# Unread products on TensorE in the prologue and the last recurrence, and masks put several times in the local attention

## What was changed

Eight unread products of 256 columns go into the prologue: one behind the beta product, three behind the values, four behind the transposes of `prep_bb`. They write a half bank that the first pair uses later. In the last recurrence, one unread product of 64 columns ends each of the four rounds `s` = 3 to 6. In each attention layer the mask of tile 0 is put a second time behind the transposes of tile 0, and the mask of tile 1 four times in a row where it was put once. A mask product overwrites its bank with the same numbers, so a repeated one changes nothing.

```diff
@@ -782,10 +782,13 @@
             for c in range(NC):
                 mm = nc.tensor.matmul(beta_bank[:, c * H:(c + 1) * H], hT[:, 0, tile(c)], beta_w[:, :], start=True, stop=True)
             mm.then_inc(beta_mm, 1)
+            keep_busy(xo[:, 0, :], T // 2)
             prep_ssq(0)
             pe.wait_ge(wts["v_in"], 16 * wts["v_loads"])
             prep_v(0)
+            keep_busy(xo[:, 0, :], T // 2, 3)
             prep_bb(0)
+            keep_busy(xo[:, 0, :], T // 2, 4)
 
             pe.wait_ge(wts["m_in"], 16 * wts["m_loads"])
             for b in range(HP):
@@ -828,6 +831,8 @@
                 if s > 2:
                     last_query(s - 1)
                 last_read(s)
+                if 2 < s < NS - 1:
+                    keep_busy(lv[:, 1, :], Q)
             turn_y(LP)
             last_new(NS - 1)
             last_add(NS - 2)
@@ -1723,7 +1728,7 @@
                         mm = nc.tensor.transpose(pb[:, 2 * c + 1, tile(m)], kn[:, c, m * P:(m + 1) * P], ident[:, :])
                     mm.then_inc(turn_mm.sem, 1)
 
-                def put_mask(layer, c):
+                def put_mask(layer, c, times=1):
 
                     if c == 0:
                         pe.wait_ge(v_copy.sem, at(v_copy, layer, 2))
@@ -1731,7 +1736,7 @@
                             pe.wait_ge(padded.sem, 1)
                     else:
                         pe.wait_ge(qkT_copy.sem, at(qkT_copy, layer, 2 * c))
-                    for e in range(2):
+                    for e in (0, 1) * times:
                         nc.tensor.matmul(pb[:, S[c] + e, :], ones[:, :], view(flags, min(c, 1) * C, [[0, AP2], [1, C]]),
                                          start=True, stop=True)
 
@@ -1853,10 +1858,11 @@
                     put_mask(layer, 0)
                     turn_q(layer, 0)
                     turn_k(layer, 0)
+                    put_mask(layer, 0)
                     turn_q(layer, 1)
                     turn_k(layer, 1)
                     score(layer, 0)
-                    put_mask(layer, 1)
+                    put_mask(layer, 1, 4)
                     turn_q(layer, 2)
                     score(layer, 1)
                     turn_k(layer, 2)
```

## The program it belongs to

```python
# delta layer: 16 heads, key and value width 64, one step for each token
q, k = q / (norm(q) + EPS), k / (norm(k) + EPS)
alpha, beta = sigmoid(h @ alpha_w + alpha_b), sigmoid(h @ beta_w + beta_b)
def step(s, inp):
    qt, kt, vt, at, bt = inp
    s = s * at[..., None]
    u = einsum('bhd,bhdv->bhv', kt, s)
    s = s + bt[..., None, None] * (kt[..., None] * (vt - u)[..., None, :])
    return s, einsum('bhdv,bhd->bhv', s, qt)
# ... output norm, gate, out_w, feed-forward, all with residuals

# local attention (8 heads, width 64, window 64), twice
sim = einsum('bhwid,bhwjd->bhwij', bq, bk)           # own window and the one before
mask = (i < j) | (i > j + WINDOW) | (j == -1)
attn = softmax(where(mask, -finfo.max, sim))
out = einsum('bhwij,bhwjd->bhwid', attn, bv)
# ... x + out @ wo, then a layer norm and a gated feed-forward part
```

## Where the time went without the edit

| what | value |
|---|---|
| time, median of 3 runs | 401.66 us (400.38 to 410.86) |
| the profiled execution: its time, the span of its slowest core (core 4) | 401.98 us, 400.2 us |
| PE, VectorE, ScalarE, GpSimd busy | 360.0, 266.4, 166.6, 157.2 us |
| chain that ended last, by engine | PE 20%, DVE 8%, ACT 1%, issue 1% |

### Profiler output for the unedited kernel

One profiled execution on the slowest core, in us unless ns is written; L12 is line 12 of the kernel. 1 busy time (PEld: TensorE's weight loads), 2 busy tenths in 40 slices (PEclk: granted clock), 3 DMA queues, 4 the chain that ended last, 5 costly groups with the idle time before them and its releaser, 6 DMA issues. The chain is left out here.

```text
span 400.2 us, 15401 instructions; the slowest of 8 cores (394.2 to 400.2 us)
## 1 busy us (share of the span) xinstructions
PE 360.0 (90%) x6658; PEld 283.3 (71%) x6658; DVE 266.4 (67%) x575; ACT 166.6 (42%) x346; POOL 157.2 (39%) x229
## 2 busy tenths in 40 slices
PE   4969999999999999999999999989997789987895
PEld 4647878878779778779679678755855676556663
DVE  4367776985985976977977876543349563495633
ACT  4714335245244243353343234221433574545752
POOL 0638584293393683674565555002002100021020
PEclk9959999999999999999999999969899899998999
DMA  6600220011120131000000000000001010010100
GB/s 159 191 1 10 57 69 10 25 34 42 29 85 22 29 83 38 17 8 3 2 3 7 2 3 3 3 2 2 0 0 28 2 27 2 2 27 2 29 0 21
DMA packets 9591, 10.78 MB, mean 27 GB/s; under 512 B 1290, under 2 KB 7348, under 8 KB 9524
## 3 DMA queue, kind: packets, MB, share of 16 engines
q1 hardware_dynamic: 9524, 9.79, 9.2%
HBM read 8.53 MB, written 0.20 MB: 22 GB/s over the span
## 5 line engine op out<-in xcount | busy, mean ns | idle before, releaser
L479 PE MATMUL b_wk<-b_td,b_em 64*64 64x64 f32 x1280 | 46.7, 220 | 4.2 <-DVE b_em L1035 3.8
L860 ACT ACTIVATE b_ysb<-b_wk 128x512 f32<-128x512 f32 x40 | 23.9, 597 | 58.5 <-PE b_wk L479 58.4
L479 PEld LDWEIGHTS b_wk<-b_td,b_em 64*64 64x64 f32 x1280 | 41.6, 135 | 7.2 <-DVE b_em L1035 6.0
L1312 POOL TENSOR_TENSOR b_mt<-b_mt,b_em 128x192 f32<-128x192 f32 x48 | 40.1, 835 | 15.0 <-DVE b_em L1035 14.8
L462 PE MATMUL b_lv<-b_kq,b_kr 64*64 64x64 f32 x1536 | 37.1, 227 | 2.5 <-issue 1.9
L1326 POOL TENSOR_TENSOR b_kr<-b_kr,b_tot 128x256 f32<-128x256 f32 x40 | 26.9, 672 | 31.3 <-PE b_lv L462 31.3
L496 PE MATMUL b_wk<-b_ysb,b_tT 64*64 64x64 f32 x1024 | 38.2, 221 | 0.1
L2161 POOL TENSOR_TENSOR d_qx<-d_qx,d_qc 128x512 f32<-128x512 f32 x6 | 7.6, 1273 | 76.6 <-DVE d_qx L2005 76.6
L462 PEld LDWEIGHTS b_lv<-b_kq,b_kr 64*64 64x64 f32 x1536 | 30.5, 136 | 8.3 <-issue 5.0
L496 PEld LDWEIGHTS b_wk<-b_ysb,b_tT 64*64 64x64 f32 x1024 | 33.8, 134 | 2.1 <-ACT b_ysb L860 1.0
L1035 DVE TENSOR_TENSOR b_em<-b_lv,w_masks 128x512 f32<-128x512 f32 x48 | 32.5, 676 | 2.8 <-PE b_lv L462 2.6
(11 more groups left out here) (314 smaller groups left out, 847.9 us busy)
## 6 DMA issues: line engine op xcount, KB each, us to landing
w_wqkv<-in_wqkv_dram SPq DMA_DIRECT2D x6, 256.0 KB
d_vs<-d_vs SPq DMA_DIRECT2D x8, 130.0 KB, 2.4
w_ff<-in_ff_w_dram SPq DMA_DIRECT2D x3, 256.0 KB, 2.7
w_w<-in_w_dram SPq DMA_DIRECT2D x4, 170.5 KB
w_wv<-in_v_w_dram SPq DMA_DIRECT2D x1, 512.0 KB, 6.8
w_wo<-in_out_w_dram SPq DMA_DIRECT2D x1, 512.0 KB, 11.3
w_awo<-in_wo_dram SPq DMA_DIRECT2D x2, 256.0 KB
w_wqka<-in_k_w_dram SPq DMA_DIRECT2D x1, 448.0 KB, 6.7
```

The lines of the kernel that those rows point to most:

```text
L479: mm = nc.tensor.matmul(wk[r, h, cols(c)], em[r, e_slot(l, h), cols(c)], td[b % 2][r, h, cols(c)], start=True, stop=True)
L860: nc.scalar.activation(ysb[:, :, :], wk[:, :, 0:TC], ACT.Copy).then_inc(y_copy.sem, 1)
L1312: nc.gpsimd.tensor_tensor(v, v, halves(em, (e_slot(l, 0) + 1) * TC + Q, n, True, TC - Q, [2 * TC, 2]), ALU.add).then_inc(mt_up.sem, 1)
```

## Measured

Run time went down by 0.78%.

The changed kernel takes 398.92 us, against 402.5 us for the kernel before in the same comparison (medians of six executions each). Two executions of each were in a slower state (408 to 411 us), and the ratio leaves them out. It is 0.9922, with a 95% interval of 0.9898 to 0.9945: faster by 0.8%. The profiled execution took 398.91 us, with a span of 397.1 us on its slowest core. Their ratios are to those times, and durations ahead of 285 us or on cores at 1.00 are set beside those above. The whole change was not run on these two chips.

What follows compares the result with a forecast made beforehand. Only the granted clock could pay, on the chain where TensorE and VectorE alternate. Gains in attention, prologue and recurrence left spans of 395.8 us (core 7) and 395.6 (core 4); with 1.8 us above the span, 397.2 us expected, range 394.4 to 401.0.

Steps and rivals of the forecast that it cites:

- rounded up: Whole kernel: 1.8 us above the span, rounded up since one of eight cores may still fall, giving 397.2 us.
- the added products cost nothing where TensorE waits: Attention: eight mask products take at most 2.4 us and fit into the 2.9 us from 311.61 to 314.49.
- The attention's gain: Both attention layers: if the masks hold the clock, six of eight cores gain 1.5 to 3 us.
- The prologue: Prologue, where all cores fall to half clock: 0.5 to 0.9 us gained if three products hold the clock.
- The recurrence: Last recurrence: only core 4 falls, gaining at most about 2 us; half counted, as four 64-column products are little.
- the sum for the slowest core: Span after gains: core 7, 399.0 - 2.6 - 0.6 = 395.8 us; core 4, 400.2 - 3.0 - 0.6 - 1.0 = 395.6.
- The strongest way to slower: Attention: clock falls anyway, mask products run at half, 1.9 us late per layer, about 405 us; chance of slower 0.03.

## Looking back

### Why the prediction was right, and which terms were off

The prediction was 397.2 us, in a range of 394.4 to 401.0; measured were 398.92. Its own sum comes to 397.6: 395.8 us of span on core 7, and the 1.8 us by which the time stood above the span. The 397.2 that it calls rounded up lies below that.

**Main cause.** The kernel became faster by 0.8% because the repeated masks hold TensorE's clock in the local attention. While VectorE works between the maximum of tile 0 and the rotated queries of tile 2, TensorE had nothing to do for 2.27 us, and on six of eight cores its clock then fell to 0.50 (1.2 GHz) just as it had to turn the queries and compute scores on the path that sets the end. With the change it stays at 1.00, and that stretch takes 12.6 us on every core and in both layers, in place of 14.1 to 14.2 on those that fell. On two chips where the kernel before took 412.5 and 412.7 us, the ratio to it with the masks taken out of the changed kernel was 0.9991 (0.9965 to 1.0016), while the mask of tile 1 put four times, with nothing else changed, gave 0.9939 (0.9917 to 0.9961). The repeated masks of both tiles without the other products gave 0.996 there, from too few executions for an interval; three of eight cores fell in the recurrence in the one that was profiled, and one of them was the slowest. The cause is the clock and not the masks as such: cores that held the clock without them took as little time as cores with them (12.6 us on cores 0 and 3 before the change). The Trainium skill's page "TensorE: Matmul & The Clock Gate", in Part 1, says that the throttled state is the default and that activity releases it; the trace agrees, with 0.50 in the products behind the idle wait and 1.00 when the repeated masks fill most of it.

**That the added products cost nothing where TensorE waits** held in the attention. The eight mask products took 1.90 us, where at most 2.4 had been counted, and 0.98 us of waiting for VectorE was left behind them. At full clock no other stretch of the attention changed by more than 0.1 us.

**The attention's gain, counted at 2.6 us on core 7 and 3.0 on core 4,** came out at 3.1 and 3.2 us (14.1 to 14.2 before and 12.6 after, in both layers). It was worked out from the queries' products, 2.05 us for tile 1 at full clock and 3.66 for tile 2. The prediction reads the first row as holding the end of the keys too; it is the queries' sixteen products alone, so the comparison is of like with like.

**The prologue, counted at 0.5 to 0.9 us if the clock holds,** gave 0.9 us (13.4 to 12.5). It held on 28 of the 32 cores that were profiled with these products; on the other four the clock still fell to 0.50 and the stretch took 13.7 us, 0.3 more than without the products. That the products cost time of their own where the clock falls all the same was not in the sum.

**The recurrence was undersized.** The prediction took half of 2 us on core 4, on the ground that four products of 64 columns are little; core 4 gained 2.3 us there. None of 24 cores with them fell, and 9 of 40 without them did, in five kernels. A core that falls takes 14.6 us against 12.3, and the products cost the others 0.1. The time of the whole kernel shows little of it: the changed kernel without them had a ratio of 0.993 (0.9896 to 0.9964), since it counts only where the falling core is also the slowest. With the masks repeated that was so: in all three profiled executions that had repeated masks and lacked these products, the longest core had fallen in the recurrence, and stood 0.6 to 2.0 us above the longest that had not.

**The step that failed** is the sum for the slowest core, 395.8 us on core 7, which measured 397.1. The named terms came or were exceeded (3.1 us for 2.6 in the attention, 0.9 for 0.6 in the prologue), but 1.6 us was given back among the eight pairs of heads (224.8 to 226.4 us), which the prediction took as unchanged, and 0.5 us in smaller changes elsewhere. That the two errors partly cancel is luck. In the second pair TensorE waited 1.1 us ahead of one product for nothing that the profile names. This wait at this product showed on 14 of 32 cores in the four kernels that have the prologue's products (0.2 to 1.1 us) and on none of 32 in the four that lack them; these have such waits behind the prologue at other products, on seven cores, of 0.2 to 0.9 us. In the four kernels with the products, the 14 cores that waited took 225.9 us on average for the pairs, the other 18 took 225.0. So the wait takes back part of what the prologue gains: its products alone made a ratio of 0.9993 (0.9973 to 1.0012).

The traces tie the wait to the loading of instructions. Each core's queue q8, which the profile calls "instruction", moves 53 packets of 16 KB. On all 32 cores the product started at least 1.3 us after the ninth of them had landed, and each of the 14 waits ended 1.3 to 1.6 us after that landing. In the four kernels without the prologue's products the same landing precedes a product a little further on in the program, where six of 32 cores waited 0.2 to 0.7 us. The added instructions thus shift the place in the program at which TensorE needs the next packet. Why the packet lands no earlier isn't shown. The Trainium skill's page "Runtime: NRT & Kernel Launch", in the section "Instruction fetch mechanics", says that the sequencer fetches an engine's instructions in blocks of 16 KiB, 256 instructions, by DMA of its own, and that the cost at a block's end is mostly hidden. The trace agrees on the blocks: waits in one execution came 511 recorded TensorE instructions apart, in another 1280, about two and five times 256. Here the cost was not hidden.

**The fall that was left.** The stage between the delta layer and the attention still falls on all cores (0.50 to 0.75 from 278 to 282 us in the kernel after). It takes 21.5 to 23.3 us on the three cores that were compared, before and after, and which core has the longer one differs between the two executions. With the waits it spreads the cores over 394.0 to 397.1 us, and the time is that of the last.

**The strongest way to slower,** that the clock falls in spite of the masks and the products run at half, was not seen on any core in the attention. In the prologue it was, on the four cores at 13.7 us.

### What to carry to other kernels

Read the granted clock of each core, stretch by stretch, before filling idle time: a core that holds its clock by itself shows what the fill can be worth, here 1.5 us for each layer, and a stage in which every core holds its clock has nothing to gain. A fill in front of a wait for another engine is free only if it ends within it, and the instructions it adds can show up as waits further on, here where the next block of instructions is needed. The time is the slowest core's, so a gain that only some cores need, or that a later wait takes back on one of them, is worth less than its size on a trace.

### What the runs showed of the hardware that was not expected

- That four products as small as those of the recurrence change whether a core falls was not expected: 9 of 40 cores fell without them and none of 24 with them, at 2.3 us for each fall.
- The clock has a further level: 0.81, granted from 285 to 289 us on and, on cores that did not fall again, kept up to 403 to 408 us, just ahead of the end. From it an idle wait of TensorE leads to 0.50 as well, and then back to 0.81, and the repeated masks prevent that too (13.8 to 13.9 us in place of 15.1). The Trainium skill's page "TensorE: Matmul & The Clock Gate", in Part 1, names a peak-current limit that takes a whole die to 13/16 of the clock. The level agrees; the whole die doesn't: with only the mask of tile 1 repeated, cores 0 and 1 had 1.00 in the attention while 2 and 3 of the same die had 0.81.
- At 0.81 the second mask of tile 0 had a price: from the first product of attention 1 to its maximum of tile 0 it took 18.4 us with it and 17.9 without. At full clock it was 16.6 in both.
- Waits of TensorE for nothing that the profile names can be set beside the packets of the instruction queue: all 24 of them behind the prologue, on 22 of 64 cores, ended 1.3 to 1.6 us after a packet of 16 KB had landed.
